# Attention with amplitude and phase heads on 8 cores: the sums of a head in one bank's 256 contiguous columns, and another order of the work on TensorE and VectorE

### Which function is being tuned?

```python
q_amp = split(softplus(x @ Wq_amp.T)); k_amp = split(softplus(x @ Wk_amp.T))
q_phi = split(pi * tanh(x @ Wq_phi.T)); k_phi = split(pi * tanh(x @ Wk_phi.T))
q_amp = q_amp / sqrt(mean(q_amp * q_amp, axis=-1, keepdims=True) + 1e-6)   # k_amp alike
scores = (q_amp*cos(q_phi) @ (k_amp*cos(k_phi)).T + q_amp*sin(q_phi) @ (k_amp*sin(k_phi)).T) / sqrt(8)
scores = scores * exp(score_log_scale)[head]; scores = where(causal, scores, -inf)
x = layernorm(x + merge(softmax(scores) @ split(x @ Wv.T)) @ Wo.T)
h = x @ W_exp + b_exp
h = butterfly(h, up_weights)          # 9 stages of 2x2 mixes over the 512 features
h = gelu(h + up_bias)
h = butterfly(h, down_weights)        # 9 stages
x = layernorm(x + h @ W_con + b_con + down_bias)
```

### Which lines change?

- The two banks of `ps_o` hold eight heads each. A head has 256 contiguous columns in one bank, so that one product covers all its query columns of a slot; before, there was one product for each tile of 128 queries. After the key tiles 0 to 7 VectorE copies all sums out (`take_first_sums`), TensorE zeroes the columns of the second query tile, and the sums of the later key tiles are added to the copy (`add_late_sums`).
- On TensorE the amplitudes of units 2, 3 and 4 stand ahead of the mean squares of unit 0; the spread of unit 1 goes to another bank and stands ahead of the late mean squares; the 20 idle matmuls (`WARM`) stand after the values and wait for the fourth tanh alone; the first row of idle matmuls has 18 in place of 12.
- On VectorE the reduction of the scales stands after the fourth bound, unit 1 is normalised ahead of all values, the high stages of the down butterfly stand after the third normalisation, those of the up butterfly after `up_mid`, and unit 4 is turned and split ahead of unit 3, as it is also placed by the DMAs.
- Several slots of `STEPS` are later.

```diff
@@ -60,15 +60,18 @@
 GH = 4
+HALVES = BANK // NQ
 NSLOT = 2
...
 V_ORDER = (3, 0, 4, 1, 2)
-STEPS = ((("spread", 2), 0), (("spread", 3), 1), (("spread", 4), 5), (("up_lo", 0), 7), (("up_lo", 1), 8), (("up_mid", 0), 12), (("up_mid", 1), 13),
-         (("up_turn", 0), 24), (("up_turn", 1), 25), (("down_mid", 0), 27), (("down_mid", 1), 28), (("down_lo", 0), 30), (("down_lo", 1), 31), (("o_turn", 0), 34),
-         (("attn_turn", 0), 35), (("wo", 0), 36), (("x1_turn", 0), 39))
+UNIT_ORDER = (0, 1, 2, 4, 3)
+STEPS = ((("spread", 2), 0), (("spread", 3), 1), (("spread", 4), 5), (("up_lo", 0), 7), (("up_lo", 1), 9), (("up_mid", 0), 13), (("up_mid", 1), 15),
+         (("up_turn", 0), 24), (("up_turn", 1), 25), (("down_mid", 0), 27), (("down_mid", 1), 28), (("down_lo", 0), 33), (("down_lo", 1), 34), (("o_turn", 0), 36),
+         (("attn_turn", 0), 37), (("wo", 0), 38), (("x1_turn", 0), 40))
+FIRST_WARM = 18
 WARM = 20
...
@@ -111,11 +115,13 @@
     begins = {min(first_slot[kt] for kt in TILES[u]): u for u in range(NU)}
-    tile_ends = [max(sl.n for sl in slots if sl.kt < (t + 1) * P // EDGE) for t in range(QT)]
+    sums_end = [[max(sl.n for sl in slots if sl.kt < (t + 1) * P // EDGE and any(b == (h // GH) // HALVES for h in sl.heads)) for b in range(QT)] for t in range(QT)]
+    sums_at = (P // EDGE - 1, KT_ORDER[-1])
+    late_from = [min(sl.n for sl in slots if sl.kt >= P // EDGE and any(b == (h // GH) // HALVES for h in sl.heads)) for b in range(QT)]
...
     misc_order = [s for s, n in STEPS] + end_order
-    early = [s for s, n in STEPS if s[0] in ("spread", "up_lo", "up_mid")]
+    early = [s for s, n in STEPS if s[0] in ("spread", "up_lo", "up_mid", "up_turn")]
     misc = {s: (i % 2, i // 2) for i, s in enumerate(misc_order)}
...
@@ -271,6 +277,9 @@
+        def late_sums(b):
+            return ps_o[:, b, :].rearrange("p (i q) -> p i q", i=HALVES)[:, :, NQ - P:NQ]
@@ -320,14 +329,15 @@
                 sp.dma_start(kq[4 + cs:P:KSTEP, :, UNITS[0]], first_parts[:, 2, cs, :]).then_inc(first_placed, 16)
-            for u in range(1, NU):
+            for i in range(1, NU):
+                u = UNIT_ORDER[i]
                 cols = slice(UNITS[u].start - BANK, UNITS[u].stop - BANK)
                 for cs in (1, 0):
-                    sp.wait_ge(hi_split, 2 * u + 2 - cs)
+                    sp.wait_ge(hi_split, 2 * i + 2 - cs)
                     for n in (0, 2):
...
                 for cs in (1, 0):
-                    sp.wait_ge(lo_split, 2 * u + 2 - cs)
+                    sp.wait_ge(lo_split, 2 * i + 2 - cs)
                     sp.dma_start(kq[2 + cs:P:KSTEP, :, UNITS[u]], parts[:, 1, cs, cols]).then_inc(placed[u], 16)
@@ -445,10 +455,7 @@
                     for blk in range(H // GH):
-                        if t == 0:
-                            pe.wait_ge(sums_taken, 1)
-                        else:
-                            pe.wait_ge(sums_taken, 2 + blk // 2)
+                        pe.wait_ge(sums_taken, 1 + QT * t + blk // HALVES)
                         ins = by_strips(m[:, blk * P:(blk + 1) * P], o_sb[:, t, blk * P:(blk + 1) * P], ident[:, :])
@@ -485,9 +492,7 @@
                     pe.wait_ge(edge_ready, 1)
-                    pe.wait_ge(tanh_done, 4)
-                    pe.wait_ge(normed, 1)
-                    keep_warm(ps_s[:, 0, :], WARM)
+                    pe.wait_ge(normed, 2)
                     pe.wait_ge(first_placed, 16 * 2 * len(PRODUCTS))
@@ -515,23 +520,23 @@
                     values_stand(2)
-                    pe.wait_ge(normed, 2)
+                    pe.wait_ge(tanh_done, NU)
                     for t in range(QT):
...
                 pe.wait_ge(exp_done, sl.n + 1)
-                heads = range(2 * sl.first, 2 * (sl.first + sl.used))
                 a = EDGE * sl.kt
-                for g in range(0, len(heads), GH):
-                    for t in range(a // P, QT):
-                        lo, hi = max(a, t * P), (t + 1) * P
-                        for h in heads[g:g + GH]:
-                            j, blk = h % GH, h // GH
-                            col = (h // 2 - sl.first) * sl.w
-                            ins = pe.matmul(ps_o[32 * j:32 * j + VW, t, blk * P + lo - t * P:(blk + 1) * P], v_ext[:, sl.kt, h, :],
-                                            prob[:, sl.n % NPROB, h % 2, col + lo - a:col + hi - a], start=False,
-                                            stop=(sl.n == tile_ends[t] and blk == H // GH - 1))
+                for b in range(QT):
+                    if sl.n == late_from[b]:
+                        pe.wait_ge(sums_taken, b + 1)
+                        pe.matmul(late_sums(b), zeros[:, 0:P], zeros[:, 0:HALVES * P].rearrange("p (i q) -> p i q", i=HALVES), start=True, stop=False)
+                for h in sl.heads:
+                    j, blk = h % GH, h // GH
+                    col = (h // 2 - sl.first) * sl.w
+                    at = blk % HALVES * NQ
+                    ins = pe.matmul(ps_o[32 * j:32 * j + VW, blk // HALVES, at + a:at + NQ], v_ext[:, sl.kt, h, :],
+                                    prob[:, sl.n % NPROB, h % 2, col:col + sl.w], start=False, stop=(sl.kt in sums_at and blk % HALVES == HALVES - 1))
                 ins.then_inc(pv_done, 1)
@@ -592,26 +597,28 @@
             pe.wait_ge(zeros_ready, 1)
-            keep_warm(ps_m[:, 0, :], 12)
+            keep_warm(ps_m[:, 0, :], FIRST_WARM)
             pe.wait_ge(amp_w_loaded, 16)
...
             phases(0)
-            pe.wait_ge(heads_ready, 1)
-            mean_squares(0)
             amplitudes(2)
...
             amplitudes(4)
+            pe.wait_ge(heads_ready, 1)
+            mean_squares(0)
             mean_squares(1)
             phases(1)
+            phases(2)
             pe.wait_ge(strips_ready, 1)
-            phases(2)
             pe.wait_ge(amp_sum, 2)
...
             phases(4)
+            pe.wait_ge(normed, 1)
+            spread(spread_bank(1), 1).then_inc(spread_made, 1)
             for u in range(2, NU):
@@ -623,8 +630,8 @@
             make_values(2)
-            pe.wait_ge(tanh_done, 5)
-            spread(spread_bank(1), 1).then_inc(spread_made, 1)
+            pe.wait_ge(tanh_done, 4)
+            keep_warm(ps_s[:, 0, :], WARM)
             pe.wait_ge(flag_ready, 1)
...
@@ -981,12 +988,21 @@
-            def take_sums(t, pieces):
...
-                dve.wait_ge(pv_done, tile_ends[t] + 1)
-                n = BANK // pieces
-                for i in range(pieces):
-                    dve.tensor_copy(o_sb[:, t, i * n:(i + 1) * n], ps_o[:, t, i * n:(i + 1) * n]).then_inc(sums_taken, 1)
+            def sums_of(t, b):
+                return o_sb[:, t, b * HALVES * P:(b + 1) * HALVES * P].rearrange("p (i q) -> p i q", i=HALVES)
...
+            def take_first_sums():
...
+                both = o_sb[:, :, :].rearrange("p t (b i q) -> p b i t q", b=QT, i=HALVES)
+                for b in range(QT):
+                    dve.wait_ge(pv_done, sums_end[0][b] + 1)
+                    dve.tensor_copy(both[:, b, :, :, :], ps_o[:, b, :].rearrange("p (i t q) -> p i t q", i=HALVES, t=QT)).then_inc(sums_taken, 1)
...
+            def add_late_sums():
...
+                for b in range(QT):
+                    dve.wait_ge(pv_done, sums_end[1][b] + 1)
+                    dve.tensor_tensor(sums_of(1, b), sums_of(1, b), late_sums(b), ALU.add).then_inc(sums_taken, 1)
@@ -1032,10 +1048,10 @@
             bound(3)
+            dve.wait_ge(scale_loaded, 32)
+            dve.tensor_reduce(over[:, :], scale_sb[:, :], AXX, ALU.max).then_inc(scale_max, 1)
             softplus(2)
             bound(4)
-            dve.wait_ge(scale_loaded, 32)
-            dve.tensor_reduce(over[:, :], scale_sb[:, :], AXX, ALU.max).then_inc(scale_max, 1)
             softplus(3)
@@ -1043,53 +1059,52 @@
             split_first()
-            values(3)
-            for u in (0, 4, 1):
+            normalise(1)
+            for u in V_ORDER:
                 values(u)
-            normalise(1)
-            values(2)
             half_angle(1)
...
             split(1)
-            for u in (2, 3, 4):
+            for u in (2, 3):
                 normalise(u)
+            dve.wait_ge(coef_loaded, 16 * 3)
+            dve.wait_ge(ffn_loaded, 16 * 2)
+            for bit in (1, 0):
+                hi_stage(1, down_feat[:, :, :], bit, down_hi_done)
+            normalise(4)
+            for i in (0, 1):
+                take_up(("up_lo", i))
             half_angle(2)
...
             for i in (0, 1):
-                take_up(("up_lo", i))
+                take_up(("up_mid", i))
+            for bit in (0, 1):
+                hi_stage(0, up_feat[:, :, :], bit, up_hi_done)
+            half_angle(4)
+            turn(4)
+            split(4)
+            for i in (0, 1):
+                take_turn(i)
+            dve.wait_ge(tail_loaded, 16 * 3)
+            link(dve.tensor_tensor(up_bias_sb[:, :], up_bias_sb[:, :], up_feat[:, :, D], ALU.add))
             half_angle(3)
...
```

(30 more changed lines are left out.)

### What does the profiler show before the change?

One profiled execution on the slowest core, in us unless ns is written; L12 is line 12 of the kernel. 1 busy time (PEld: TensorE's weight loads), 2 busy tenths in 40 slices (PEclk: granted clock), 3 DMA queues, 4 the chain that ended last, 5 costly groups with the idle time before them and its releaser, 6 DMA issues.

```text
span 106.1 us, 4166 instructions; the slowest of 8 cores (104.3 to 106.1 us)
## 1 busy us (share of the span) xinstructions
PE 82.4 (78%) x1614; PEld 56.6 (53%) x1615; DVE 58.3 (55%) x129; ACT 57.2 (54%) x85; POOL 40.4 (38%) x90
## 2 busy tenths in 40 slices
PE   2779398969479999999998593039999977779940
PEld 2364133629367767767664271026777764657730
DVE  5672619559949940998999805951242221233331
ACT  0405048799893587788898654003675569230220
POOL 4991000899779887898750000000000020002030
PEclk9999958999976999999999999855899999999999
DMA  0999370000360171026473300000000000000011
GB/s 8 263 186 291 126 218 6 0 0 3 104 182 23 49 201 53 0 55 170 132 202 102 102 6 9 0 0 6 0 6 0 6 9 0 6 0 6 3 36 29
DMA packets 7228, 6.90 MB, mean 65 GB/s; under 512 B 1314, under 2 KB 6308, under 8 KB 7204
## 3 DMA queue, kind: packets, MB, share of 16 engines
q1 hardware_dynamic: 6628, 6.32, 21.1%
q10 hardware_dynamic: 576, 0.27, 1.2%
HBM read 2.91 MB, written 0.13 MB: 29 GB/s over the span
## 4 chain that ended last, share of the span: by engine, by line
PE 43%; DVE 21%; issue 18%; ACT 7%; DMA 4%; DVEq 1%; POOL 1%; POOLq 1%; ACTq 0%
PE ps_o L532 10%; PE ps_m L367 6%; PE ps_s L506 6%; PE ps_s L360 5%; DMA w_sb<-w_in 4%; PE ps_s L392 3%; PE ps_m L386 3%; DVE hi_a L941 3%; DVE hi_b L941 3%; ACT phase L664 2%; DVE parts L920 2%; ACT phase L658 2%; DVE amp L859 2%; DVE up_feat L992 1%; DVE up_feat L943 1%
## 5 line engine op out<-in xcount | busy, mean ns | idle before, releaser
L689 ACT ACTIVATE prob<-ps_s 128x960 f32<-128x960 f32 (+11 forms) x42 | 34.9, 862 | 22.0 <-PE ps_s L511 21.7
L532 PE MATMUL ps_o<-prob,v_ext 128*9 128x128 f32 (+7 forms) x768 | 24.2, 246 | 1.3 <-issue 1.3
L830 POOL TENSOR_TENSOR rstd<-lnv,minus_half 128x1 f32<-128x1 f32 x4 | 2.2, 555 | 46.8 <-DVE lnv L980 46.8
L532 PEld LDWEIGHTS ps_o<-prob,v_ext 128*9 128x9 f32 x768 | 12.9, 91 | 5.7 <-issue 2.0
L506 PE MATMUL ps_s<-kq_words 64*128 64x256 f16 (+15 forms) x256 | 15.4, 225 | 0.7 <-issue 0.7
L506 PEld LDWEIGHTS ps_s<-kq_words 64*128 64x128 f16 x256 | 6.7, 95 | 9.1 <-issue 8.6
L360 PE MATMUL ps_s<-xT_sb,w_sb 128*128 128x512 f32 (+1 forms) x12 | 8.1, 830 | 1.3 <-DMA w_sb<-w_in 1.3
L511 PE MATMUL ps_s<-one_hot,mask_keys 64*128 64x32 bf16 (+5 forms) x84 | 8.0, 186 | 0.2 <-issue 0.2
L367 PE MATMUL ps_m<-down_feat,mid_wide 128*32 128x128 f32 x32 | 2.7, 419 | 6.3 <-DVE down_feat L943 6.3
L650 ACT ACTIVATE soft<-ps_s 128x512 f32<-128x512 f32 x4 | 2.4, 597 | 9.3 <-PE ps_s L360 9.3
L701 ACT ACTIVATE hidT<-ps_s,up_bias_sb 128x128 f32<-128x128 f32 x8 | 2.3, 369 | 8.2 <-PE ps_s L584 4.4
(11 more groups left out here) (150 smaller groups left out, 170.8 us busy)
## 6 DMA issues: line engine op xcount, KB each, us to landing
kq_words<-parts SPq DMA_DIRECT2D x18, 128.0 KB, 2.4
xT_sb<-xT SPq DMA_DIRECT2D x4, 256.0 KB, 5.9
kq_words<-first_parts SPq DMA_DIRECT2D x6, 128.0 KB, 2.7
lo_sb<-lo_coef SPq DMA_DIRECT2D x1, 512.0 KB, 6.9
kq_words<-parts SPq DMA_DIRECT2D x6, 64.0 KB, 2.2
up_feat<-up_x SPq DMA_DIRECT2D x1, 258.0 KB, 2.9
w_sb<-w_in ACTq DMA_DIRECT2D x2, 128.0 KB, 5.3
down_feat<-down_x SPq DMA_DIRECT2D x1, 256.0 KB, 2.6
```

Of the source, the lines that this page charges most:

```text
L532: ins = pe.matmul(ps_o[32 * j:32 * j + VW, t, blk * P + lo - t * P:(blk + 1) * P], v_ext[:, sl.kt, h, :], prob[:, sl.n % NPROB, h % 2, col ...
L689: ins = act.activation(prob[:, sl.n % NPROB, :, 0:n], ps_s[:, 2 * s:2 * s + 2, 0:n], ACT.Exp, scale=DOWN)
```

### How fast was the old version?

| | |
|---|---|
| time, median of 3 runs | 107.86 us (107.08 to 108.38) |
| the profiled execution's own time | 107.68 us |
| its span on the slowest core | 106.1 us (cores: 104.3 to 106.1) |
| TensorE (PE) busy | 82.4 us, 78% |
| VectorE (DVE) busy | 58.3 us, 55% |
| ScalarE (ACT) busy | 57.2 us, 54% |
| GpSimd (POOL) busy | 40.4 us, 38% |
| L532, products with the values | 768 matmul records, 24.2 us busy |
| L689, exponentials of the scores | 42 instructions, 34.9 us busy, mean 862 ns |
| first score matmul, last product with the values | 34.7 us and 91.2 us |

### What was expected?

The prediction took TensorE to bound attention where it isn't waiting, and the start to be a chain. It summed 107.9 - 7.0 - 1.0 - 3.5 - 1.5 + 2.0 = 96.9 and predicted 96.8 us, between 93.0 and 101.0.

### What happened to the run time?

Change in run time: -12.5%.

| | before | after |
|---|---|---|
| time, median | 107.67 us (107.08 to 108.38) | 94.25 us (93.97 to 94.30) |
| ratio | | 0.8745, 95% interval 0.8687 to 0.8803 |
| span of the profiled execution | 106.1 us | 92.7 us |
| PE, DVE, ACT busy | 82.4, 58.3, 57.2 us | 77.5, 61.2, 57.1 us |
| products with the values | 768 records, 24.2 us busy | 512 records, 23.1 us busy |

In some executions, one of the changed kernel at 100.48 us among them, the cores of one die had a lower clock and a longer span; such executions are left out of the times here, and where too few others exist, kernels are compared by the mean span of their undisturbed cores, those with a granted clock above 0.9 (105.0 us for the kernel before, 91.4 us for the changed one).

A forecast was written before the change was run, and what follows sets the result against it.

The forecast's parts named there:

- The step on the wait: Attention: with VectorE's down stages early, TensorE's waits of 6.3 and 1.3 us for high stages mostly go, 7.0 us gained.
- The step on the clock: Behind TensorE's long wait in attention: 6 us of work at granted clock 0.76 speeds up without the wait, 1.0 us counted.
- The step on the start: Start: amplitudes ahead, scales reduced earlier, idle matmuls moved; sines 2 to 3 us sooner, 3.5 us gained in all.
- The step on the products and the copy: Wide slots: 8 records instead of 16 save 1.5 us; ScalarE's exponentials as bound and the copy take back 2.0 us.

### Why was the prediction right in its direction and its range, and short in two terms?

The kernel went from 107.7 to 94.3 us; 96.8 us was foretold, between 93.0 and 101.0.

**The main cause is the place of VectorE's down stages, together with an order that brings TensorE to them sooner.** In the kernel before, TensorE waited 6.3 us for the high stages of the down butterfly and 1.3 us for those of the up butterfly. After the change neither wait is there. With only the down stages put back behind the last split, the changed kernel took 107.6 us, against 107.9 us of the kernel before beside it, and TensorE waited 11.1 us for them. With only the down stages moved early, the kernel before took 103.0 us, 4.9 us less. So the move is worth 4.9 us alone and 13.3 us on top of all the rest. The parts don't add, as the sum of the prediction took for granted: with the stages late, everything that brings TensorE sooner to the first product that needs their result turns mostly into a longer wait there. That the total still came out within the range is in part luck, since the terms that were too small stand against a loss of 2.6 us near the end that no term held.

**The step on the wait (VectorE has room for the down stages early, and both waits go): right, size about right.** I took 7.0 us for both waits. The stretch from TensorE's first transposition of the folded up weights (up_turn) to its first down product (down_mid) shrank from 9.75 to 3.02 us, 6.7 us, and the 1.3 us ahead of it went too. VectorE had room for the stages where I had read it: they run from 33.0 to 38.5 us, and no wait for a split of unit 2 follows. The wait was also partly something else than the stages: with the stages put back, VectorE stood 3.04 us without a releaser directly behind a skipped branch, and the chain of the kernel before has 2.78 us of the same kind at 61.5 us. In the changed kernel the next VectorE instruction behind that branch came 0.8 us after the splits, released by TensorE, and with only the layout of the sums put back VectorE idled 0.2 to 0.4 us there. The Trainium skill, "Runtime: NRT & Kernel Launch", section "Instruction fetch mechanics", says that a taken branch whose target lies outside the window of loaded pages makes the engine fetch that page first. The traces agree with it as far as the place of the gap goes; that the gap is such a fetch, and why these two kernels are spared, isn't shown.

**The step on the clock (behind the long wait TensorE works at a low clock, and that comes back): right, a little small.** I took 1.0 us. The work behind the wait, down_mid to the scores of key tile 8, went from 4.39 to 2.83 us, 1.6 us, as the granted clock over it was 0.53 before and 1.00 after. With the stages put back the clock was 0.50 at 61 to 70 us, the lower of its two levels (1.2 GHz), in and behind 11.1 us without work. The Trainium skill, "TensorE: Matmul & The Clock Gate", section "HAM oscillation — how this bites in real kernels", describes the same sequence, a wait for data and then work at the lower level. The trace agrees.

**The step on the start (with the amplitudes ahead of the squares, the sines and then the first scores come sooner): right in mechanism, too small at the first scores.** I counted 3.5 us; the first scores came 6.85 us sooner on the slowest core (33.3 to 27.3 us as a mean of the eight). I had expected ScalarE 2 to 3 us ahead, and its table load stands 4.9 us earlier, at 15.73 us. What I missed is that TensorE stands twice for squares with the old order, those of unit 0 and those of unit 1, and that its clock can fall behind the first wait. With the old order alone put back, the kernel took 97.9 us, 3.6 us more, and the table load stood at 19.1 us in place of 15.7 as a mean of the eight cores. On four of them the clock stayed at 1.00 and the two waits took 3.7 us; on the other four the clock fell, to 0.55 on the slowest core, and the table load came at 19.1 us on average as well. So the order makes these 3.4 us with the lower clock or without it. In the kernel before, the two cores that kept 1.00 had the table load at 18.7 us and the first scores at 31.2 and 31.3 us; on the six others, whose clock fell, they stood at 19.2 to 20.9 us and 33.3 to 34.7 us. So what the slowest core gained beyond the order goes with the clock (0.53 over 14 to 17 us, and 3.68 us for the 20 idle matmuls where those two cores took 2.34) and with its later beginning (its first squares at 12.59 us, 11.2 us there); how it divides isn't shown. Only part of the start reaches the end: the new start alone gave the kernel before 3.5 us (as the mean span of the cores with a granted clock above 0.9). That this is the number I had counted is luck, as I had counted it at the first scores.

**The step on the products and the copy (half the records save 1.5 us, ScalarE as a new limit and the copy take back 2.0): wrong in both halves.** The working also had a slip, as 0.06 us in 30 slots are 1.8 us and not 1.5. A wide slot's products take 0.62 us with 8 records as with 16, and a slot with three pairs of heads takes the same 1.09 us up to the next scores, so halving the records gained next to nothing there. ScalarE set no limit: it waited 13.1 us in all for scores. With the old layout put back, the mean span of the cores with a granted clock above 0.9 was 93.1 us against 91.4, so layout, copy and zeroing together save 1.7 us where I had a net loss of 0.5. What shrank is TensorE's idle time without a releaser, on average 4.0 us with the old layout and 1.7 us with the new one; what these gaps are isn't shown. The copy cost little: one bank can be copied while the other is still being filled, and no wait of TensorE for it stands in the list of the changed kernel.

**What was given back.** From the scores of key tile 8 to the last product the changed kernel takes 1.84 us more. In its list of waits there are 0.7 us for the normalised first tile (its turn is now two slots behind the product with `Wo`, three before), 0.5 us for the placing of unit 4, 0.4 us for an exponential, and two of 0.3 us for small results of VectorE. With the old layout of the sums this stretch is as long (17.5 to 18.4 us), so the layout is not its cause. The later slots of the steps were read, not tried, and they can't be all of it: with the down stages put back the slots are the same, and the stretch takes 16.4 to 17.3 us (15.8 to 16.8 before, 17.7 to 19.9 in the changed kernel). Behind the last product another 0.79 us are lost, with 0.7 us of idle time without a releaser in it.

**What stays open.** The down stages alone give 4.9 us and the new start alone 3.5 us; the layout gives 1.7 us in the changed kernel. That leaves some 3.3 us of 13.4 for unit 4 ahead of unit 3, the up stages ahead of both, and for the parts helping each other. No run took them apart. The kernels with the old order there wait 0.4 to 3.2 us for the up stages, by core and kernel, and the changed kernel not at all.

### What carries over to other kernels?

Look for the work that an in-order engine does late although its inputs were there early, and put it into a stretch in which that engine idles. Find out first whether a wait like this stands behind a gain that you plan elsewhere: with 4.6 us of VectorE's work in the old place, a start 6.9 us sooner and a better layout together were worth next to nothing (107.6 against 107.9 us; 1.2 us in the mean span of the cores with a granted clock above 0.9). Price a wait of TensorE with the work behind it, which here ran at half the clock. And before two rows of a timeline are compared, count their records: a group can be cut where another one begins.

### What did the runs show of the hardware?

- TensorE's clock can fall behind a short wait, and the length of the wait alone didn't decide it. In one execution of the changed kernel five cores had a granted clock of 0.57 to 0.61 over 28 to 32 us and three kept 1.00. The five had waited 1.1 to 2.1 us for the placing of unit 0, the three 0.9 to 1.7 us, and some cores of either group up to 0.8 us more right behind the first scores. With the spread of unit 1 late, six cores waited 2.0 to 2.1 us for the fifth tanh; on three the clock fell, on three it stayed.
- With the 20 idle matmuls directly ahead of the scores, the way from the first scores to the first up_turn took 23.9 to 24.3 us on the six cores with a granted clock above 0.9; with the wait for the placing between them it was 23.9 to 26.1 us.
- Directly behind a skipped branch VectorE stood idle for 2.6 to 3.1 us on the eight cores of one kernel. In another that differs in where 10 instructions stand it was 0.8 us, up to a release by TensorE, and with the old layout of the sums 0.2 to 0.4 us on the six cores with a granted clock above 0.9.
- Half the records at twice the columns took the same 0.62 us.
